# One more seven-product piece in a split-precision graph layer, with the last drain moved

### Which function is being tuned?

```python
support = x @ weight
y = (1.0 - ts) * support + ts * (adj @ support)
out = layernorm(x + y)          # over the last axis, eps 1e-5
```

### Which lines change?

The set of seven-product pieces becomes 3, 8, 8, 7 pieces by pair (from 3, 8, 8, 6): 12 takes the place of 13 in pairs one and two, 14 that of 13 in pair zero, and pair three gets 12. Piece 4 of pair three is carried as well. The input rows for the final addition of pairs one and two are loaded at pieces 14 and 15 of their own pair; they were loaded at pieces 0 and 1 of the next. In pair three the drain comes one piece later, its ScalarE copy after the loop, and the last low part of piece 15 comes after the first z operation.

```diff
-SEVEN = ((9, 11, 13), (3, 5, 6, 8, 9, 11, 13, 14), (3, 5, 6, 8, 9, 11, 13, 14), (3, 5, 6, 8, 9, 11))
+SEVEN = ((9, 11, 14), (3, 5, 6, 8, 9, 11, 12, 14), (3, 5, 6, 8, 9, 11, 12, 14), (3, 5, 6, 8, 9, 11, 12))
-CARRIED = ((), (2, 4), (2, 4), (2,))
+CARRIED = ((), (2, 4), (2, 4), (2, 4))
-FORMED = (5, 6, 8, 9, 11, 13, 14, 3)
+FORMED = (5, 6, 8, 9, 11, 12, 14, 3)
-GUEST = 13
+GUEST = 12
-DRAINS = {(1, 0): 0, (2, 0): 1, (3, 0): 2, (3, SEVEN[3][-1] + 2): 3}
+ROWS_AT = PIECES - 2
+DRAINS = {(1, 0): 0, (2, 0): 1, (3, 0): 2}
...
-                    if q > 0 and k < 2:
-                        if q == 1:
-                            sp.wait_ge(x_lo_made, PIECES)
-                        else:
-                            sp.wait_ge(stored, (q - 1) * 16)
-                        load_rows(q - 1, 4 * k)
-                        load_rows(q - 1, 4 * k + 2)
+                    if q == 1 and k < 2:
+                        sp.wait_ge(x_lo_made, PIECES)
+                        load_rows(0, 4 * k)
+                        load_rows(0, 4 * k + 2)
+                    if 0 < q < PAIRS - 1 and k >= ROWS_AT:
+                        sp.wait_ge(stored, q * 16)
+                        load_rows(q, 4 * (k - ROWS_AT))
+                        load_rows(q, 4 * (k - ROWS_AT) + 2)
...
+            keep_p1(PAIRS - 1)
             act.wait_ge(used, SLOT[PAIRS - 1, LAST - 1] + 1)
...
                     if q == PAIRS - 1 and k == LAST + 1:
                         low_part(LAST + 2, R1_BLOCKS)
+                        drain(q)
                         low_part(LAST + 1, R2_BLOCKS)
-                    if q == PAIRS - 1 and k == LAST + 2:
-                        low_part(LAST + 2, R2_BLOCKS)
...
             last_z(direct(q)[:, 0:2, :], slice(0, 2), ALL_ROWS, 1).then_inc(last_z_made, 1)
+            low_part(LAST + 2, R2_BLOCKS)
             dve.wait_ge(hi_made, HI[q, PIECES - 1] + 1)
```

### What does the profiler show before the change?

How to read it: one execution, slowest core, us unless ns; L and a number is a source line. 1 busy time by engine, 2 the same in 40 slices (tenths; PEclk the granted TensorE clock), 3 DMA queues, 4 the chain that set the end, 5 groups by cost and what they waited for, 6 DMA issues and landing times.

```text
span 367.1 us, 4388 instructions
## 1 busy us (share of the span) xinstructions
PE 360.1 (98%) x1699; PEld 301.5 (82%) x1699; DVE 335.0 (91%) x409; ACT 217.3 (59%) x214; POOL 9.0 (2%) x14
## 2 busy tenths in 40 slices
PE   8999999999999999999999999999999999999993
PEld 6888888888898888888888888888889888878892
DVE  4898999989899999998997999999979999999586
ACT  5768466673774677556647368756374446875012
POOL 0000000000210000000101000000010000000000
PEclk9999999999999999999999999999999999999998
DMA  7999788626979978466488996764579866755002
GB/s 223 393 406 406 247 329 306 237 71 273 234 246 293 378 268 305 170 245 269 130 215 208 371 367 257 287 245 156 153 255 251 340 240 221 251 230 206 2 1 114
DMA packets 21524, 89.93 MB, mean 245 GB/s; under 512 B 2432, under 2 KB 3712, under 8 KB 13568
## 3 DMA queue, kind: packets, MB, share of 16 engines
q1 hardware_dynamic: 18912, 79.96, 58.7%
q0 software_dynamic: 1440, 5.24, 8.0%
q10 hardware_dynamic: 1152, 4.46, 3.1%
HBM read 80.22 MB, written 4.19 MB: 230 GB/s over the span
## 4 chain that ended last, share of the span: by engine, by line
PE 98%; DVE 1%; issue 0%; DVEq 0%; ACT 0%; ACTq 0%
PE banks L888 86%; PE banks L976 6%; PE banks L937 4%; PE banks L882 1%; PE banks L921 1%; PE banks L1033 0%; DVE rows_x L854 0%; DVE stats L723 0%; DVE rows_x L827 0%; DVE last_std L868 0%; DVEq L149 0%; ACT last_half_std L550 0%; DVE idle L758 0%; DVE last_moments L859 0%; DVE last_rough L864 0%
## 5 line engine op out<-in xcount | busy, mean ns | idle before, releaser
L888 PE MATMUL banks<-adj_hi,x_hi 128*128 128x512 f32 (+1 forms) x378 | 144.7, 383 | 0.0
L888 PE MATMUL banks<-adj_lo,x_hi 128*128 128x512 f32 (+1 forms) x378 | 144.6, 382 | 0.0
L888 PE MATMUL banks<-adj_hi,x_lo 128*128 128x512 f32 (+1 forms) x375 | 143.3, 382 | 0.0
L888 PEld LDWEIGHTS banks<-adj_hi,x_hi 128*128 128x128 f32 x378 | 71.1, 188 | 14.3 <-DVE adj_lo L619 0.4
L888 PEld LDWEIGHTS banks<-adj_lo,x_hi 128*128 128x128 f32 x378 | 71.1, 188 | 13.5
L888 PEld LDWEIGHTS banks<-adj_hi,x_lo 128*128 128x128 f32 x375 | 70.5, 188 | 13.9
L418 ACT ACTIVATE adj_hi<-adj_raw 128x2048 fp32r<-128x2048 f32 x34 | 64.3, 1906 | 20.9 <-DMA adj_raw<-adj_cols 14.2
L619 DVE TENSOR_TENSOR adj_lo<-adj_raw,adj_hi 128x2048 fp32r<-128x2048 f32 x27 | 61.4, 2287 | 2.8 <-ACT adj_hi L418 2.4
L429 ACT ACTIVATE adj_hi<-adj_raw 128x1024 fp32r<-128x1024 f32 x25 | 26.6, 1063 | 62.0 <-DVE adj_raw L578 62.0
L625 DVE TENSOR_TENSOR adj_lo<-adj_raw,adj_hi 128x1024 fp32r<-128x1024 f32 x50 | 58.9, 1220 | 0.5
L629 DVE TENSOR_TENSOR sum_lo<-adj_sum,sum_hi 128x1536 fp32r<-128x1536 f32 x25 | 43.9, 1755 | 1.7
(11 more groups left out here) (111 smaller groups left out, 373.8 us busy)
## 6 DMA issues: line engine op xcount, KB each, us to landing
adj_raw<-adj_cols SPq DMA_DIRECT2D x59, 1024.0 KB, 6.0
rows_x<-x_pieces SPq DMA_DIRECT2D x31, 256.0 KB, 5.5
adj_lo<-adj_raw POOLq DMA_DIRECT2D x10, 512.0 KB, 6.7
z<-x_cols SPq DMA_DIRECT2D x16, 256.0 KB, 6.9
out<-rows_x ACTq DMA_DIRECT2D x3, 1024.0 KB, 4.3
adj_raw<-adj_cols SPq DMA_DIRECT2D x11, 256.0 KB, 6.5
adj_raw<-adj_cols SPq DMA_DIRECT2D x4, 512.0 KB, 9.2
out<-rows_x ACTq DMA_DIRECT2D x1, 768.0 KB, 3.2
```

Of the source, the lines that this page charges most:

```text
L888: mm = nc.tensor.matmul(ps, xp, ap, start=(first and i == 0), stop=(last and i == 2))
```

### How long did it take before?

| what | before |
|---|---|
| median of three runs | 368.99 us |
| profiled execution | 369.49 us, span 367.1 us |
| TensorE matmul busy | 360.1 us (98%), 1699 instructions |
| VectorE busy | 335.0 us (91%), 409 instructions |
| ScalarE busy | 217.3 us (59%), 214 instructions |
| granted TensorE clock | 0.997 |
| TensorE's share of the chain that ended last | 98% |
| third step of forming the sums (L578) | 0.69 us each, x25 |
| 1 MB load of a piece, issue to landing | 6.0 us |
| 512 KB accumulating DMA of a carried piece | 6.7 us |

### Did it help?

Run time stayed within half a per cent, down by 0.35%.

The changed kernel takes 367.69 us, the median of 22 runs; the kernel before, run beside it, 369.27 us. The ratio is 0.9965 with a 95% interval of 0.9952 to 0.9978, so the change is worth 0.8 to 1.8 us. The forecast was 368.3 us, range 367.9 to 369.1, from a gain of 0.68 us. The profiled execution of the changed kernel took 367.82 us with a span of 366.0 us, at a granted clock of 0.999.

The account below looks back on a forecast made before the run. The prediction took TensorE to bound the kernel throughout: three matmuls fewer at 0.2268 us save 0.68 us, everything else hidden, so 368.99 - 0.68 = 368.31 us. It predicted 368.3 us, range 367.9 to 369.1.

Parts of the forecast that it names:

- TensorE bounds the kernel, and an additional seven-product piece takes 3 x 0.2268 = 0.68 us off: First microseconds to tail: TensorE sets the time; one more seven-product piece takes 3 matmuls off the path, 0.68 us.
- the whole chain shows no wait of TensorE but the one for its warm-up: Whole run before the change: TensorE waits only for warm-up; mid-run is one unbroken stretch, 360 matmuls in 81.63 us.
- change no amount of work: Earlier row loads, like moving 13 to 12 and pair zero's later drain, were expected to be hidden, adding nothing to the sum.
- The carried piece pays for the extra sums: Last pair, VectorE: piece 12 costs 4.4 us more, carried piece 4 takes 2.3 back, net 2.1 us more; 3.33 us tail idle absorbs it.
- The tail just fits: Tail: piece 15's last low part, after the z operation, ends near 348.45 us, just before TensorE arrives at 348.6 us.
- The last drain: Last pair: it waits for piece 12's sums, one piece later, yet ends over a microsecond before VectorE's first direct-bank operation.
- The way to the slower side: Last low part or those of pieces 10 to 13 late, TensorE waits 1.5 us or more: 369.8 us; slower by over 0.2%, 0.08.

### Why was the prediction right in direction and too small?

**The measured outcome and its causes.** The kernel became 0.8 to 1.8 us faster (369.27 to 367.69 us by the medians). The forecast was 0.68 us and 368.3 us; the measured median is 0.2 us below the lower end of the forecast range, 367.9 us. There are two reasons for the gain. Three matmuls fewer are 0.68 us. The larger part, about a microsecond, is the place of the row loads at the start of the last pair: with these loads alone moved, the kernel before fell from 369.68 to 368.67 us (ratio 0.9972, 0.9962 to 0.9982), and with them put back the changed kernel stood at 369.72 us, the whole gain gone. So the gain of the three matmuls too depends on the moved loads. What is left of the change, the spacing of the pieces, the later drain and the carry, is worth nothing that can be measured: with all of it but the seventh piece the kernel took 368.51 us, with the moved loads alone 368.58 us.

**TensorE bounds the kernel, and an additional seven-product piece takes 3 x 0.2268 = 0.68 us off.** This held. The changed kernel with six such pieces in the last pair took 368.51 us, 0.8 us more (timed apart from it), and the last stretch of the chain was 68.26 us for 318 matmuls against 67.58 us for 315.

**That "the whole chain shows no wait of TensorE but the one for its warm-up".** This step failed. It was read from the chain and from the waits of the matmuls. The chain merges the matmuls of a line into one stretch, and a pause inside it is not set apart. The weight loads had the pause: 0.42 us of idle time ahead of piece 10 of the last pair, until VectorE had made its low part. It could also have been read from the chain: the stretch was 68.63 us, and its matmuls account for 68.28 us. The Trainium skill, "Perfetto Trace Analysis", in the section "Tensor Engine Instruction (MATMUL, LD_WEIGHTS)", says that the profiler estimates a matmul's end and does not observe it. Whether it does so here no run shows, but the records overlap: they are 0.39 us long at a distance of 0.2268 us, so the matmul that waited, recorded with 0.50 us, follows the one before with no idle time. The starts show the pause, 322.04 and 322.42 us, and so does the weight load.

**That the earlier row loads "change no amount of work", so that they would be hidden.** This step failed too, and it cost most: the sum put the row loads at nothing, and they were worth about 1.0 us. The amount of work was indeed the same, but not the order. In the last pair the SyncE queue is held until 260.2 us by a wait for the place of the second weight load. The 1 MB load of piece 2 stood behind that and behind two row loads of 256 KB. It was issued at 261.6 us and ended ScalarE's wait at 268.3 us. The z copies of ScalarE come after that piece, and VectorE idled 2.45 us for them. With the row loads gone from there, the piece was issued at 260.57 us and was used at 265.66 us, and VectorE did not idle. After that VectorE worked from 273.1 to 343.3 us without a wait, so it made nothing good: at piece 10 it was still 1.7 us later than with the loads moved (320.07 against 318.38 us), and TensorE waited. The Trainium skill, "DMA: Bandwidth & Descriptors", in the section "Queues, rings and completion order", says that each DMA engine takes the descriptors of a queue in ring order. The traces fit: 1.0 us of the delay is issue, and from issue to use the load took 6.7 to 7.4 us behind the row loads (three traces) and at most 5.1 us without them (five traces).

**The size of the hidden wait.** The profiled execution of the kernel before shows only 0.35 to 0.42 us of it. Moving the loads was worth about 1.0 to 1.1 us by the medians. The spans tell why the two can differ: the profiled execution had a span of 367.1 us, while the kernel before had a median span of 367.65 us beside the experiments, with executions from 366.5 to 369.4 us. (Its time of 369.49 us was high only for what lies outside the span, 2.4 us where most executions have 1.8 to 1.9 us.) With all of the row loads moved the median span was 366.7 us in seven runs, from 366.5 to 367.0 us. So the profiled execution seems to be one with little of the wait; how much of it the median execution has was not traced.

**The carried piece pays for the extra sums.** VectorE's 4.4 us more and 2.3 us less were the right durations (its busy time rose by 2.3 us, from 335.0 to 337.3 us), but the carry was not needed: without it the changed kernel took 367.93 us, and its last pair has no wait of TensorE. In the kernel before, it gained nothing that could be measured either (369.46 against 369.47 us). What made room for the seventh piece was the 1.7 us that VectorE won at piece 10 by the row loads; the carry brought it a further 1.1 us there, which TensorE did not need.

**The tail just fits.** This held, and closely. The last low part of piece 15 was forecast to end near 348.45 us with TensorE there at 348.6 us. It ended at 347.99 us (start 346.77 us), and TensorE reached the piece at 348.17 us without a wait. Both are about 0.4 us earlier than forecast, which is the wait that had vanished, and the margin was 0.18 us. The last drain, forecast to end over a microsecond before the first z operation of the tail, ended 2.4 us before it (343.19 and 345.57 us).

**The way to the slower side.** Low parts coming late in the last pair, with TensorE waiting 1.5 us or more and 369.8 us, did not come to pass in the changed kernel. The mechanism named for it, the carried piece that holds a place in the ring longer, was there: the load of piece 5 was issued 2.7 us later than without the carry, and VectorE idled 1.04 us for it, but TensorE did not wait. With the row loads put back the forecast size came: five waits of 2.11 us in all, and 369.72 us. The late row loads set that off; whether it would have been as much without the carry was not run.

### What carries over to other kernels?

An engine with 98% busy time can still wait: count the instructions of the longest stretch of the chain, multiply by their distance, and look at the weight loads' idle time for what is missing. Ahead of a large load that a whole chain of engines stands behind, nothing should be issued that is needed only later, above all just after a wait that has already held the queue. If the engine that feeds the bound one has no reserve, a delay at its start stays: of the 2.4 us here, 1.7 us were still there 47 us later.

### What did the runs show that was not expected?

- A load of 1 MB behind two loads of 256 KB ended the wait for it 6.7 us after its issue, and without them it was in use at most 5.1 us after; with the 1.0 us of issue, half a megabyte at the wrong place made that load 2.6 us later.
- Carrying a low part by an accumulating DMA, to take 2.3 us of work from VectorE, moved VectorE's later work ahead by about a microsecond only, and bought no time that could be measured.
- Two of the 22 runs of the changed kernel took 371.2 and 371.6 us, while all others lie within 367.39 and 368.04 us. Such runs came with five of the eight kernels, the one before too (371.25 us), and up to 373.26 us with the row loads put back, so they do not belong to the change. No trace was taken of one, so what they wait for stays open.
